# Moving ScalarE's copies of keys, values and queries to between the exponentials of two attention units

**Profiler page.** The page is one execution under the profiler, slowest core; times in us unless marked ns, Lnnn a source line. Parts: engine busy times, 40 slices in busy tenths (PEclk is TensorE's granted clock), DMA queues, the critical chain, the costliest instruction groups (busy, mean ns, idle before and its releaser), DMA issues. The chain is left out here.

```text
span 1030.0 us, 19457 instructions
## 1 busy us (share of the span) xinstructions
PE 878.7 (85%) x5848; PEld 708.4 (69%) x5848; DVE 628.1 (61%) x1843; ACT 518.9 (50%) x1650; POOL 377.4 (37%) x710
## 2 busy tenths in 40 slices
PE   3683507988889999999999999999869999999996
PEld 1353406878867777676777767677647888888885
DVE  7697684335455676666667576665657645546543
ACT  2335102333477776767767676776743343342432
POOL 5105156011165656566665556655530000000000
PEclk9895557998999999999999999999979999999999
DMA  9100016554410000000000000000000000000000
GB/s 316 59 1 0 0 36 189 175 184 149 165 33 6 7 6 2 6 5 5 5 5 5 0 5 5 5 1 1 1 1 1 7 4 11 11 10 10 1 11 20
DMA packets 39712, 37.79 MB, mean 37 GB/s; under 512 B 4992, under 2 KB 31456, under 8 KB 39264
## 3 DMA queue, kind: packets, MB, share of 16 engines
q1 hardware_dynamic: 37600, 32.81, 10.2%
q0 software_dynamic: 2048, 4.20, 1.3%
HBM read 26.77 MB, written 10.22 MB: 36 GB/s over the span
## 5 line engine op out<-in xcount | busy, mean ns | idle before, releaser
L780 POOL TENSOR_SCALAR pb<-pb,rec 128x128 f32<-128x128 f32 (+1 forms) x512 | 219.2, 451 | 199.5 <-DVE rec L963 199.3
L1046 ACT ACTIVATE pb<-ps_s,neg 128x128 f32<-128x128 f32 (+1 forms) x512 | 207.1, 452 | 6.7 <-DVE neg L956 6.7
L956 DVE TENSOR_REDUCE neg<-ps_s 128x4 f32<-128x1024 f32 (+1 forms) x96 | 113.1, 1219 | 111.1 <-PE ps_s L1201 94.5
L1189 PE MATMUL ps_s<-kt,qt 64*128 64x128 f32 (+1 forms) x1024 | 102.9, 340 | 29.7 <-ACT qt L1035 27.1
L1046 ACT ACTIVATION_READ_ACCUMULATOR pb<-ps_s,neg 128x1 f32 x512 | 122.7, 240 | 0.0
L1189 PEld LDWEIGHTS ps_s<-kt,qt 64*128 64x128 f32 x1024 | 75.8, 188 | 64.4 <-ACT qt L1035 33.1
L1219 PE MATMUL ps_t<-ident,pb 128*128 128x128 f32 x768 | 105.7, 282 | 4.8 <-ACT ot L1065 2.3
L1219 PEld LDWEIGHTS ps_t<-ident,pb 128*128 128x128 f32 x768 | 87.1, 144 | 23.5 <-issue 12.6
L1053 ACT ACTIVATE pt<-ps_t 128x1024 f32<-128x1024 f32 x48 | 49.2, 1025 | 85.1 <-PE ps_t L1219 85.1
L1394 POOL TENSOR_TENSOR rs_out<-ve_out,neg_half 128x4 f32<-128x4 f32 x8 | 8.1, 1008 | 224.9 <-DVE ve_out L1463 224.9
L968 DVE COPY pt<-ps_t 128x1024 f32<-128x1024 f32 x48 | 58.4, 1217 | 16.6 <-PE ps_t L1219 16.6
(11 more groups left out here) (271 smaller groups left out, 1923.1 us busy)
## 6 DMA issues: line engine op xcount, KB each, us to landing
w1b<-in SPq DMA_DIRECT2D x46, 256.0 KB, 2.9
sorted_x<-zero SPq DMA_DIRECT2D x1, 2944.0 KB, 13.2
xin<-sorted_x SPq DMA_DIRECT2D x46, 64.0 KB, 2.5
sorted_y<-res SPq DMA_DIRECT2D x46, 64.0 KB, 2.6
xs<-in SPq DMA_DIRECT2D x4, 512.0 KB, 5.8
w<-in SPq DMA_DIRECT2D x1, 2048.0 KB, 18.0
w<-in SPq DMA_DIRECT2D x2, 1024.0 KB, 7.6
out<-xs SPq DMA_DIRECT2D x8, 256.0 KB, 2.3
```

The lines of the kernel that those rows point to most:

```text
L780: last = pool.tensor_scalar(v, v, rec[u % 2][:, j:j + 1], 1.0, ALU.mult, ALU.mult)
L956: dve.reduce_max(neg[u % 2][:, 0:heads], banks_of(u).rearrange("p (e k) -> p e k", e=heads), AX.X, negate=True).then_inc(q["max_ready"], 1)
L1046: last = act.activation(pb[u % 2][:, c], s[:, c], ACT.Exp, bias=neg[u % 2][:, j:j + 1], accum_out=tot[u % 2][:, j:j + 1])
L1189: pe.matmul(s[:, par * 512 + j * size:par * 512 + (j + 1) * size], qt[slot][m, p * W + rows:p * W + rows + P], kt[slot][m, 0:size], start= ...
```

**Timings so far.**

- time, median of 3: 1035.18 us (1030.33 to 1043.4)
- the profiled execution's own time: 1031.83 us
- its span: 1030.0 us
- granted TensorE clock, mean: 0.936
- busy, share of the span: PE 85%, PE weight load 69%, DVE 61%, ACT 50%, POOL 37%
- from first to last matmul of scores: 268.8 to 736.3 us

**Task.**

```python
def _L1_attn_ref(x, w_q, w_kv, w_out, ln_g, ln_b, lno_g, lno_b):
    xn = _layernorm(x, ln_g, ln_b)
    q = jnp.einsum('bnc,ec->bne', xn, w_q)
    kv = jnp.einsum('bnc,ec->bne', xn, w_kv)
    k, v = jnp.split(kv, 2, axis=-1)
    q = q.reshape(b, n, HEADS, DIM_HEAD).transpose(0, 2, 1, 3)
    ...
    sim = jnp.einsum('bhid,bjd->bhij', q, k)
    sim = jnp.where(causal_mask, max_neg, sim)
    attn = jax.nn.softmax(sim.astype(jnp.float32), axis=-1).astype(sim.dtype)
    out = jnp.einsum('bhij,bjd->bhid', attn, v)
    out = out.transpose(0, 2, 1, 3).reshape(b, n, HEADS * DIM_HEAD)
    out = jnp.einsum('bne,ce->bnc', out, w_out)
    return _layernorm(out, lno_g, lno_b)
```

**Modification.** In each window ScalarE has two fillers. Before, one stood ahead of its copy of the transposed unit and one behind it, and both units' exponentials came last without a break. Now the one that stood ahead stands between the exponentials of the two next units, and thus earlier by most of a window: chunk 3 of the queries goes from the first window of its sequence to the third of the sequence before, chunk 1 from the third to the second, keys and values (with the half of a projection that their helper copies first) from the second to the first.

```diff
@@ -1077,14 +1077,6 @@
                             take_out(b, w - 1)
                         elif later(b, 1):
                             take_out(b - 1, 2)
-                        if w == 0 and later(b, 1):
-                            take_queries(b, slot, 3)
-                        if w == 1 and prep:
-                            take_keys(b + 1, other)
-                        elif w == 1:
-                            take_projection(b - 1, other, 0)
-                        if w == 2 and prep:
-                            take_queries(b + 1, other, 1)
                         copy_turned(b, 2 * w)
                         if prep:
                             if w == 0:
@@ -1095,9 +1087,20 @@
                                 take_queries(b + 1, other, 2)
                         elif w == 0:
                             take_projection(b - 1, other, 1)
-                        if exists(b, w + 1):
-                            for nb, nu in pair(b, w + 1):
-                                exponent(nb, nu)
+                        following = pair(b, w + 1) if exists(b, w + 1) else []
+                        for nb, nu in following[0:1]:
+                            exponent(nb, nu)
+                        if prep:
+                            if w == 0:
+                                take_keys(b + 1, other)
+                            elif w == 1:
+                                take_queries(b + 1, other, 1)
+                            else:
+                                take_queries(b + 1, other, 3)
+                        elif w == 0:
+                            take_projection(b - 1, other, 0)
+                        for nb, nu in following[1:2]:
+                            exponent(nb, nu)
```

**Effect.** Change in run time: -0.67%.

The changed kernel takes 1026.41 us (median of 20 runs, 1024.34 to 1029.93) against 1033.5 us before (median of 20, 1030.33 to 1043.4). The ratio is 0.9933 with a 95% interval of 0.9918 to 0.9948: 7 us faster, clear of noise and far under 2%. The profiled execution took 1025.15 us, its span is 1023.4 us, 6.6 us less than before.

A forecast was written before the change was run, and what follows sets the result against it. TensorE's queue and its waits were taken to set the attention stage's time. About 0.6 us saved in each of 15 sequences, 9 us, came off 1035.2 us, giving 1026 us, with a range of 1017 to 1035 us.

The forecast's parts named there:

- main cause: Attention's third window: TensorE waits for ScalarE's copy of the queries, 15 waits of 1.8 us, 27.1 us in all.
- How much of the wait goes: Third window: scores start 0.75 us earlier, not 1.8, behind unit 5's exponentials; about 0.6 us remains per sequence.
- hold-up by GpSimd: Third window: GpSimd's weighing of unit 5 ends near 631.26, so transposes start near 631.35, against 631.94 before.
- The delayed exponentials: First and second windows: second unit's exponentials end 0.8 and 0.5 us later; at most a few tenths of new wait.
- The slack: First and second windows: TensorE asks for the second unit's bank only after the previous unit's scores, about 1.1 us.
- the prediction's way to slower: TensorE waits for delayed exponentials in all three windows: 27 us added, 11 us gained, 1051 us; over 2% slower: 0.04.

**Why the prediction was right, and which terms it missed.**

The prediction was 1026 us, 9 us less, with a range of 1017 to 1035 us. Measured were 1026.41 us, 7 us less than before. Its direction, its main cause and its total held. Two terms were left out of its sum, a cost of 7.0 us and a gain of 3.2 us, and they offset each other only in part.

**The main cause: one wait of TensorE.** TensorE works through a sequence's attention in three windows, each of which finishes one pair of its six units (0 to 5) and makes the scores of the next pair; the third makes those of the next sequence. Before, TensorE stood still for 1.80 us in each of 15 third windows until ScalarE had copied the second chunk of the next sequence's queries (chunk 1), which stood behind the exponentials of unit 5 and two copies of outputs. With that copy ahead of those exponentials the wait is 1.12 us, now for the exponentials, and third windows take 9.38 in place of 10.06 us. Moving this copy alone took the kernel from 1032.48 to 1018.69 us, a ratio of 0.987; the third windows were 13.2 us shorter in sum, 3.2 us of it by the clock (see below), and the others as before. The prediction named this wait as the cause.

**How much of the wait goes: right in kind, a little low.** It held that only part of the 1.80 us goes, since the scores also wait for unit 5's exponentials, now about 0.5 us later: 0.75 us gained at the scores, of which 0.6 us would be left because GpSimd's weighing of unit 5 would hold up the transposes. Measured were 0.68 us less wait at the scores, and 0.68 us left in the window: the transposes follow the scores by 3.34 us in both traces (628.60 to 631.94 before, 620.99 to 624.33 after). The hold-up by GpSimd did not come. The prediction had GpSimd start as long after the exponentials as before, 0.65 us; it started 0.44 us after them (620.84 to 621.28) and ended at 624.08, 0.25 us ahead of the transposes. So this part was 10.2 us and not 9. One more copy in the same place made each third window 0.49 us longer and the whole 1033.01 us, although ScalarE was busy for only 7.97 of the window's 9.87 us. The Trainium skill ("PSUM — Partial Sum Buffer", section "Engine vs sequencer instructions") says that ScalarE's queue is strictly first in, first out and that matmuls keep program order. The trace agrees: ScalarE idled elsewhere in that window, and yet the extra 0.48 us between the starts of the two copies reached TensorE whole.

**The delayed exponentials: a term that was seen and put at nothing.** The other moved copies also stand ahead of exponentials for which TensorE waits. The prediction saw that the second unit's exponentials end later in the first and second windows too, set the new wait at a few tenths of a microsecond at most, and then left it out of the sum. By window it was of that size, 0.33 us in the median first window and 0.13 us in the second, but over all 29 of them it is 7.0 us. The slack had been taken as 1.1 us, the duration shown for eight matmuls. Ahead of the first window's second unit the weight loads of the unit before end 0.97 us after the window's start, and the exponentials 1.14 us after it, as these rows show, two of the kernel before and then five of the changed one:

```profile
606.00 2.03 PE L1189 MATMUL ps_s<-kt,qt 64*128 64x128 f32 x24
607.95 1.09 PE L1219 MATMUL ps_t<-ident,pb 128*128 128x128 f32 x8
...
598.62 0.97 PEld L1192 LDWEIGHTS ps_s<-kt,qt 64*128 64x128 f32 x16 [0.81 <-issue]
598.63 2.33 PE L1192 MATMUL ps_s<-kt,qt 64*128 64x128 f32 x24
...
599.51 0.26 ACT L1046 ACTIVATION_READ_ACCUMULATOR pb<-ps_s,neg 128x1 f32 x1
...
599.82 0.73 PEld L1192 LDWEIGHTS ps_s<-kt,qt 64*128 64x128 f32 x8 [0.23 <-ACT pb L1046]
...
600.89 1.09 PE L1222 MATMUL ps_t<-ident,pb 128*128 128x128 f32 x8
```

The wait is a gap of 0.23 us in the weight loads, within one group of matmuls, which takes 2.33 us where it took 2.03 us before. The window has no other growth: the transposes behind this group start 2.26 us after the opening and not 1.95, 0.31 us later, and the window is 0.32 us longer. With all moves but that of chunk 1 the first and second windows cost 7.3 us more and the kernel took 1043.54 us. This was also the prediction's way to slower, there at 27 us for three windows; it exists, at a quarter of that size.

**The clock: not in the sum at all.** Twice before the change, after a wait of 1.80 us, TensorE ran at 1.2 GHz for about 3 us (granted clock 0.50, and 0.85 on average over such a window), and each such window took 1.6 us more, 3.2 us in the profile. After the change, at a wait of 1.12 us, none did, in two profiles, and over whole runs the mean granted clock was 0.938 to 0.942 against 0.934 to 0.938 before. That it goes with the wait, and not with the order of the copies, is shown by the changed kernel with two extra copies of chunk 1: its wait is 2.10 us and two windows ran at half clock again. Why only some of the windows with such a wait do, and how many in a run, is not shown: 2 and 2 in the two profiles before, 5 with the other copies moved, at the same wait of 1.80 us. The Trainium skill ("TensorE: Matmul & The Clock Gate", Part 1) calls throttled the default state, which activity releases, and has the two levels 1.2 and 2.4 GHz. The traces agree in that the clock fell around the end of TensorE's longest regular wait of this stage, in all eleven windows between 0.2 us before and 1.2 us after it, and was back at full speed while TensorE worked on.

**The sum as it was.** 10.2 us from the wait, 7.0 us given back by the delayed exponentials, 3.2 us from the clock: 6.4 us, against 6.49 us in these windows and 6.6 us between the spans. The prediction had 9 us, nothing and nothing. What it left out on either side cancelled in part, and the gain was still 2 us smaller than forecast. That the time itself came out at 1026 us is luck in part: the forecast started from 1035.2 us, the median of three times, and the median of 20 is 1033.5 us, so a start 1.7 us too high met a gain 1.9 us too high.

**What to carry to other kernels.**

Moving a side copy on a partly idle engine is not free when work that a full engine waits for stands behind it: price it at both places, where it leaves and where it lands. Move only the one that ends a wait; here moving one copy brought 13.8 us, and with the other copies moved as well only 7 were left. And a slack is read here between the end of the last weight load ahead of the dependent matmul and the releasing instruction's end, not from a group's printed duration (1.1 us was read here, against 0.97 us to the last weight load); waits inside a group show only as a longer group.

**What the hardware showed that was not expected.**

A wait of 1.80 us in a stage where TensorE is otherwise nearly always busy went with half clock in 2, 2 and 5 of 15 cases, and one of 2.10 us in 2 of 15; waits of 1.12 and 1.61 us in none of 45 and 15. Each case cost 1.5 to 1.6 us. So a short wait that comes back in each sequence can cost more than itself: 9 windows of 45 with the 1.80 us wait paid nearly the same amount once more.
